# Reordering the tail of a GRU, attention and mixture-of-experts block

**Trace summary.** The page is one execution under the profiler, slowest core; times in us unless marked ns, Lnnn a source line. Parts: engine busy times, 40 slices in busy tenths (PEclk is TensorE's granted clock), DMA queues, the critical chain, the costliest instruction groups (busy, mean ns, idle before and its releaser), DMA issues.

```text
span 413.2 us, 14035 instructions
## 1 busy us (share of the span) xinstructions
PE 377.3 (91%) x5664; PEld 271.9 (66%) x5664; DVE 324.8 (79%) x691; ACT 204.2 (49%) x378; POOL 231.0 (56%) x184
## 2 busy tenths in 40 slices
PE   8777788889996999999999999999997978999995
PEld 3655567765654566666665665666666676888884
DVE  2444444446799999999999999999999876978886
ACT  1346666647776166165273471661656334344332
POOL 9335666665899659859859679499693000000000
PEclk9999999999999999999999999999999889999999
DMA  7940000002010100301201102001000000000000
GB/s 235 442 186 0 0 2 1 0 2 103 2 53 2 52 0 0 102 0 32 69 0 60 41 0 76 25 0 51 2 2 0 2 2 3 1 27 8 18 25 25
DMA packets 5974, 17.06 MB, mean 41 GB/s; under 512 B 960, under 2 KB 2368, under 8 KB 5568
## 3 DMA queue, kind: packets, MB, share of 16 engines
q1 hardware_dynamic: 5808, 16.49, 11.5%
q10 hardware_dynamic: 144, 0.26, 0.2%
HBM read 15.70 MB, written 1.05 MB: 41 GB/s over the span
## 4 chain that ended last, share of the span: by engine, by line
PE 69%; DVE 18%; ACT 5%; issue 3%; DMA 2%; POOL 0%; SPq 0%; DVEq 0%; POOLq 0%
PE ps_qk L352 9%; PE ps_qk L353 9%; PE ps_qk L354 9%; PE ps_o L477 7%; PE ps_s L461 6%; PE ps_o L375 5%; PE ps_o L352 5%; PE ps_o L353 5%; PE ps_o L354 5%; PE ps_s L352 3%; PE ps_s L353 3%; PE ps_s L354 3%; DVE p_bd L903 2%; DMA w_gru<-w_hh_dram 2%; DVE stateT L851 2%
## 5 line engine op out<-in xcount | busy, mean ns | idle before, releaser
L1143 POOL TENSOR_TENSOR arena<-arena 128x1024 f32<-128x1024 f32 x32 | 75.3, 2364 | 42.1 <-DVE arena L870 42.0
L677 ACT COPY k_bd<-arena 32x1024 f32<-32x1024 f32 x64 | 66.8, 1044 | 7.1 <-POOL arena L1143 6.3
L352 PE MATMUL ps_qk<-hs_hi,w_lo 128*128 128x512 f16 (+2 forms) x184 | 53.2, 316 | 0.9 <-POOL hs_lo L1121 0.9
L353 PE MATMUL ps_qk<-hs_lo,w_hi 128*128 128x512 f16 (+2 forms) x184 | 53.0, 314 | 0.0
L354 PE MATMUL ps_qk<-hs_hi,w_hi 128*128 128x512 f16 (+2 forms) x184 | 53.0, 314 | 0.0
L903 DVE STREAM_TRANSPOSE p_bd<-soft 32x512 f32<-32x512 f32 x64 | 44.9, 702 | 1.0
L866 DVE TENSOR_TENSOR arena<-ps_qk,tab 128x1024 f32<-128x1024 f32 x30 | 36.6, 1218 | 6.9 <-PE ps_qk L354 6.9
L477 PE MATMUL ps_o<-p_bd,v_s 128*64 128x128 f32 x512 | 33.1, 285 | 5.0 <-DVE o_lo L914 4.2
L375 PE MATMUL ps_o<-w_gru,stateT 128*32 128x128 f32 x512 | 20.6, 278 | 17.8 <-DVE stateT L851 17.2
L832 DVE SCALAR_TENSOR_TENSOR cand<-reset,ps_o 128x64 f32<-128x64 f32 x32 | 7.1, 220 | 37.8 <-ACT reset L636 37.8
L694 ACT COPY v_s<-ps_o 128x512 f32<-128x512 f32 x32 | 18.8, 586 | 36.4 <-PE ps_o L354 36.4
(11 more groups left out here) (138 smaller groups left out, 979.1 us busy)
## 6 DMA issues: line engine op xcount, KB each, us to landing
raw_qk<-w_qk_dram SPq DMA_DIRECT2D x6, 512.0 KB, 3.3
arena<-w_first_dram SPq DMA_DIRECT2D x1, 2520.0 KB, 16.1
arena<-w_first_dram SPq DMA_DIRECT2D x1, 2100.0 KB, 20.5
raw_v<-w_v_dram SPq DMA_DIRECT2D x7, 256.0 KB, 2.5
raw_o<-w_o_dram SPq DMA_DIRECT2D x7, 256.0 KB, 2.6
w_gru<-w_conv_dram SPq DMA_DIRECT2D x1, 1024.0 KB, 4.8
out_dram<-arena SPq DMA_DIRECT2D x4, 256.0 KB, 2.2
w_gru<-w_ih_dram SPq DMA_DIRECT2D x1, 768.0 KB, 6.8
```

The source lines that it names most:

```text
L352: pe.matmul(ps, a_lo, b_hi, start=first, stop=False)
L353: pe.matmul(ps, a_hi, b_lo, start=False, stop=False)
L677: last = nc.scalar.copy(k_bd[rows, :, half * BH:(half + 1) * BH, h, :], k_s[rows, :, half * BH:(half + 1) * BH, :])
L1143: nc.gpsimd.tensor_tensor(into, both[:, 0], both[:, 1], ALU.add).then_inc(qk_rotated, 1)
```

**Starting point.**

- time, median of 3: 414.36 us
- profiled execution, its own time: 414.99 us
- its span: 413.2 us, granted clock 0.991
- PE busy: 377.3 us (91%)
- DVE busy: 324.8 us (79%)
- ACT busy: 204.2 us (49%)
- POOL busy: 231.0 us (56%)
- chain that ended last: PE 69%, DVE 18%, ACT 5%, issue 3%, DMA 2%

**Reference program.**

```python
x = x + attention(gru(cond, x))            # 32 heads of 64, x is (32, 32, 256)
y = causal_depthwise_conv(x, w=cond) + b   # 32 taps, one weight per sequence and channel
logits = y @ router_w.T                    # 1024 tokens, 8 experts
vals, idx = top_k(logits, 2)
share = softmax(vals)
hidden = silu(y @ w1[e]) * (y @ w2[e])     # every expert e for every token
expert_out = hidden @ w3[e]
x = x + sum(share * expert_out[idx])
```

**Change tried.** Five things change. Both `turn_residual` calls stand before the first convolution, and ScalarE copies the residual out before it takes the heads of `y`. VectorE turns the second channels' first half before it takes the tail of the first channels' second half. The experts' outputs go around four PSUM banks (`sums`), two in `ps_o` and two in `ps_qk`, so that `contract` waits for the combination of four experts before instead of two. The routing product comes after the second expert's `expand`, and VectorE's routing is cut into four parts spread over the experts that follow, with the first combinations moved back by up to two experts. The last quarter is stored tile by tile, each tile after its own last combination.

```diff
+        def sums(e):
+            return ps_o[:, e % 4, :] if e % 4 < 2 else ps_qk[:, e % 4, :]
...
-            with sp.Fori(0, QUARTERS) as n:
+            with sp.Fori(0, QUARTERS - 1) as n:
...
+            for q in range(QTILES):
+                sp.wait_ge(tile_done, q + 1)
+                sp.dma_start(out[QUARTERS - 1, q], out_f[:, (QUARTERS - 1) * QTILES + q, :]).then_inc(stored, 16)
...
             pe.wait_ge(x2_updated, 4 * GROUPS + 2)
             turn_residual(0)
+            pe.wait_ge(x2_updated, 4 * GROUPS + 4)
+            turn_residual(1).then_inc(residual_turned, 1)
             pe.wait_ge(conv_bd_act, 2)
             pe.wait_ge(conv_bd_dve, CB - 1)
             convolve(0)
-            pe.wait_ge(x2_updated, 4 * GROUPS + 4)
-            turn_residual(1).then_inc(residual_turned, 1)
             convolve(1)
...
                     expand(n, e)
-                    if first and e == 0:
+                    if first and e == 1:
                         route_tokens()
                         pe.wait_ge(residual_ready, 2)
                     if not (first and e < 2):
                         pe.wait_ge(hidden_split, n * EXPERTS + (e - 1))
-                        if not (first and e < 4):
-                            pe.wait_ge(combined, n * EXPERTS + (e - 3))
+                        if not (first and e < 6):
+                            pe.wait_ge(combined, n * EXPERTS + (e - 5))
                         contract((e - 2) % EXPERTS)
...
+            take_residual(0)
+            take_residual(1)
             head_y(0, 0)
             head_y(0, 1)
-            take_residual(0)
             head_y(1, 0)
             head_y(1, 1)
-            take_residual(1)
...
             turn_y(0, 0)
             turn_y(0, 1)
             tail_y(0, 0)
+            turn_y(1, 0)
             tail_y(0, 1)
-            turn_y(1, 0)
+            tail_y(1, 0)
             turn_y(1, 1)
-            tail_y(1, 0)
             tail_y(1, 1)
...
+            def first_quarter():
+                hidden(0, 0, True)
+                tail_hidden(0, 0)
+                hidden(0, 1, True)
+                tail_hidden(0, 1)
+                find_top()
+                hidden(0, 2, True)
+                find_places()
+                tail_hidden(0, 2)
+                hidden(0, 3, True)
+                share()
+                tail_hidden(0, 3)
+                choose()
+                combine(0, 0, 1, True)
+                hidden(0, 4, True)
+                combine(0, 1, 2, True)
+                tail_hidden(0, 4)
+                hidden(0, 5, True)
+                combine(0, 2, 3, True)
+                tail_hidden(0, 5)
+                combine(0, 3, 4, True)
+                for e in range(6, EXPERTS):
+                    hidden(0, e, True)
+                    combine(0, e - 2, e - 1, True)
+                    tail_hidden(0, e)
...
+            combine(QUARTERS - 1, EXPERTS - 2, TOTAL - 1, False)
+            dve.wait_ge(contracted, TOTAL)
+            dve.wait_ge(combined, TOTAL - 1)
+            for q in range(QTILES):
+                tile = (QUARTERS - 1) * QTILES + q
+                nc.vector.scalar_tensor_tensor(out_f[:, tile, :], sums(EXPERTS - 1)[:, q * DIM:(q + 1) * DIM],
+                                               pick[:, tile, 2, EXPERTS - 1:EXPERTS], out_f[:, tile, :],
+                                               ALU.mult, ALU.add).then_inc(tile_done, 1)
```

More of the change, by code:

```diff
@@ L56 @@
 QTILES = QT // P
+TOTAL = QUARTERS * EXPERTS
 HALF_FIRST = ((0, 0), (0, 1), (1, 0), (1, 1))
@@ L299, in block_kernel @@
         combined = sem("combined")
+        tile_done = sem("tile_done")
         stored = sem("stored")
@@ L344, in _ @@
                     .then_inc(stored, 16)
-            sp.wait_ge(stored, 16 * QUARTERS)
+            for q in range(QTILES):
+                sp.wait_ge(tile_done, q + 1)
+                sp.dma_start(out[QUARTERS - 1, q], out_f[:, (QUARTERS - 1) * QTILES + q, :]).then_inc(stored, 16)
+            sp.wait_ge(stored, 16 * (QUARTERS - 1 + QTILES))
         @block.tensor
@@ L566, in contract @@
                 for q in range(QTILES):
-                    mm = three(ps_o[:, e % 2, q * DIM:(q + 1) * DIM],
+                    mm = three(sums(e)[:, q * DIM:(q + 1) * DIM],
                                hid_hi[:, e % 2, q * P:(q + 1) * P], hid_lo[:, e % 2, q * P:(q + 1) * P],
@@ L618, in _ @@
                 pe.wait_ge(hidden_split, at + 1)
-                pe.wait_ge(combined, at - 1)
+                pe.wait_ge(combined, at - 3)
                 contract(e)
@@ L793, in quarter @@
                 for e in range(EXPERTS):
+                    silu(n, e, first)
                     if first and e == 2:
@@ L797, in quarter @@
                             .then_inc(odds_ready, 1)
-                    silu(n, e, first)
                     head_hidden(n, e, first)
@@ L1029, in find_top, with find_places @@
                     .then_inc(margin_ready, 1)
+            def find_places():
                 for q in range(TILES):
@@ L1033, in find_top, with share @@
                 nc.vector.tensor_copy(top_f[:, :, :], top_at[:, :, :]).then_inc(top_cast, 1)
-            def choose():
+            def share():
                 dve.wait_ge(odds_ready, 1)
@@ L1041, in choose @@
                     .then_inc(shares_ready, 1)
+            def choose():
                 dve.wait_ge(top_cast, 1)
@@ L1078, in combine @@
                     row = out_f[:, tile, :].rearrange("p o c -> p (o c)")
-                    last = nc.vector.scalar_tensor_tensor(row, ps_o[:, e % 2, q * DIM:(q + 1) * DIM],
+                    last = nc.vector.scalar_tensor_tensor(row, sums(e)[:, q * DIM:(q + 1) * DIM],
                                                           pick[:, tile, 2, e:e + 1].rearrange("p o c -> p (o c)"), row,
@@ L1082, in combine @@
                 last.then_inc(combined, 1)
-            def quarter(n, first=False):
+            def first_quarter():
[23 more added lines that the diff above has]
+                    tail_hidden(0, e)
@@ L1085, in quarter @@
+            def quarter(n):
                 for e in range(EXPERTS):
-                    hidden(n, e, first)
-                    if first and e == 2:
-                        choose()
+                    hidden(n, e, False)
                     if e >= 2:
-                        combine(n, e - 2, n * EXPERTS + (e - 1), first)
-                    elif not first:
+                        combine(n, e - 2, n * EXPERTS + (e - 1), False)
+                    else:
                         combine(n - 1, EXPERTS + e - 2, n * EXPERTS + (e - 1), False)
@@ L1094, in quarter @@
                     tail_hidden(n, e)
-                    if first and e == 0:
-                        find_top()
-            quarter(0, first=True)
+            first_quarter()
             with dve.Fori(1, QUARTERS) as n:
                 quarter(n)
-            for e in range(EXPERTS - 2, EXPERTS):
-                combine(QUARTERS - 1, e, (QUARTERS - 1) * EXPERTS + (e + 1), False)
+            combine(QUARTERS - 1, EXPERTS - 2, TOTAL - 1, False)
+            dve.wait_ge(contracted, TOTAL)
```

**Effect.** Change in run time: -1.1%.

The kernel after takes 409.66 us, median of four runs (408.97 to 410.9), the kernel before 414.34 us (413.93 to 415.25): a ratio of 0.9887, 95% interval 0.9859 to 0.9916, or 4.68 us gained. The prediction said 2.95. The change is clear of the noise.

The account below looks back on a forecast made before the run. The prediction took TensorE to pace the kernel after the attention stage. Gains of 2.25 (front), 0.4 (routing) and 0.3 (end) sum to 2.95 us, taking 414.36 to about 411.4 us, range 410.5 to 412.7.

Parts of the forecast that it names:

- the transposes off the chain: Front: second residual transposes, moved from between the convolutions into TensorE's empty stretch before them, take 2.25 us off the chain.
- the routing: Ahead of the second expert: spreading VectorE's clustered work saves restarts after short waits, 0.1 to 0.5 us, taken as 0.4.
- the stores: End: a store per tile halves what is left to move after the last combination, about 0.3 us.
- the starting point of the sum: Whole kernel before the change: 414.36 us, from which the predicted gains were taken.
- The danger that the prediction named: First experts: moved transposes shift the clock's fall there, six us at half speed give 3 us back, 414.5 us; no separate chance.
- The four banks, at nothing: Long expert loop: TensorE is always busy, so four PSUM banks remove a wait nobody is waiting in; no gain.

**Why the gain was larger than predicted.**

The prediction had the right direction and the right main cause, and a sum that was too small: 2.95 us (2.25 for the transposes off the chain, 0.4 for the routing, 0.3 for the stores) against a measured 4.68.

**The step that failed** is the starting point of the sum. It took the 414.36 us and the one profile as the kernel's settled state and had no term for the code ahead of the change, whose clock falls in some executions and not in others. That fall alone is 1.66 us of the difference between the two profiles. At equal counts of it the kernels differ by 3.7 us, so about 1.0 us of the 4.68 goes with that fall; whether by chance, or because the change makes it rarer, stays open. Of its own terms the stores were mis-sized most, 0.55 us instead of 0.3.

**Main cause: the front.** The second residual transposes stood between the two convolutions, and every expert waits for the second one. Moved into the stretch in which TensorE had nothing to do, they left the chain: the first expert starts 17.09 us after the last attention tail instead of 19.30. With the front alone put back, and the rest of the change kept, the kernel took 412.97 us against 410.6 with the whole change (both with an idle stretch of the attention filled with other products), and the transposes were on the chain again with 2.99 us. The new order of VectorE and ScalarE around them shows no share of its own: from the last product of the convolution to the first expert it is 2.62 us with the old order and with the new one.

**The transposes' price, 2.25 us, was right for the one execution that it was read from, and low on average.** The prediction put all of it down to the transposes' place; a part is the fallen clock in which they ran. In three profiles with the old order they took 2.24, 2.44 and 2.99 us; the first expert came after 19.30, 19.50 and 19.98 us. After the empty 2.8 us ahead of the convolution the granted clock stood at 0.50, the lower of the two levels (1.2 GHz), and went back to 2.4 GHz while the transposes ran: over them it was 0.83, 0.75 and 0.60 in the three profiles. With that stretch filled by eleven other products it was 1.00, they took 1.87 us, and the first expert came after 18.82 us: the clock is 0.5 to 1.2 us of the front, the place 1.7 us. (That kernel took 413.56 us against 414.41, a difference that is not clear of the noise.) In 33 executions the kernel before never had a mean clock above 0.996; the kernel after had 0.999 or 1.000 in six of nine. The danger that the prediction named, a fall shifted into the experts at a price of 3 us, did not come: the clock from 344 to 356 us is 1.00. (By its own terms that case adds up to 414.4 us, not to the 414.5 that it names.)

**What the sum had no term for: the difference between executions ahead of the change.** In the code that both kernels share, the clock falls in some executions after TensorE has had nothing to do for 2.0 to 2.2 us, at 128 us in three of the eight profiles and at 320 us in two, and 32 products then take 2.96 to 3.63 instead of 1.97 us. The profile of before had this fall and was read as the kernel's normal state. An execution whose mean clock shows one more fall takes 1.5 us longer in either kernel. Judged by their mean clock, 19 of 33 executions of the kernel before had it, and three of nine of the kernel after (one of the first four, and those four gave the measured 409.66). Executions with equally many such falls differ by 3.7 us, which is the change's own worth; the other microsecond of the 4.68 goes with the falls. For the four executions behind the 414.34 us no clock is on record, so their falls were not counted. Nor did filling the stretch at 318 us in the kernel before make it faster (ratio 0.9999): the fall was gone there and had come at 128 us. The Trainium skill says of this, in "TensorE: Matmul & The Clock Gate", section "Part 1: The HAM clock gate", that the monitor's window is free-running and that the point of transition is therefore different from run to run. The traces agree in so far as the same idle 2.19 us was followed by a clock of 0.58 in one execution and of 1.00 in another; that the window is the reason is not shown by any run here. Whether three of nine against 19 of 33 is chance, or the change makes the fall rarer, stays open.

**Routing, 0.4 us: right.** From the first expert to the last combination it is 65.21 us in three profiles with the whole change, instead of 65.68 before, 0.47 less. It comes from where the prediction put it, the restarts after short waits: in the first quarter two products of the kernel before start 0.28 and 0.18 us late, and none do after. No run puts the routing back alone, and ScalarE's `Tanh` for the shares, which moved behind the third expert's `silu`, is part of the same 0.47 us.

**The four banks, at nothing: right for the long loop, wrong for the first quarter.** The prediction saw in them the removal of "a wait that nobody is waiting in". In the long loop that holds with the new order too: with two banks put back TensorE was busy 44.00 of 44.00 us from 356 to 400 us. But spreading the routing moves the first combinations back, and then two banks do hold TensorE up. With two banks and the new order it waited 1.68 us for the first combination, and the stage took 67.05 us, 1.4 more than before the change (one execution, in a stage whose length repeats within 0.01 us elsewhere). In this order of the routing the 0.47 us cannot be had without them.

**Per-tile stores, 0.3 us: about half of what they brought.** From the last combination's start to the end it is 3.11 and 3.15 us in two profiles with the new stores, 3.69 and 3.68 us in two with the single one: 0.55 us. The first store can start after the first tile, and each of the two smaller transfers lands in 1.8 instead of 2.2 us. That is 0.4 us; where the remaining 0.15 us comes from is not shown.

So with the falls ahead of the change left out: about 2.5 (front, the mean of the three profiles against 17.05) + 0.47 + 0.55 = 3.5 us by the traces, and 3.7 by the executions' times.

**What to carry to other kernels.**

Compare two profiles first where the code is the same: a difference there does not come from what the change does behind it, and may be one between executions. Work that is ready early but stands between two links of the chain belongs into the stretch where the engine waits anyway; it leaves the chain, and here it kept TensorE's clock up too (1.00 over the convolution, where it was 0.50). And judge a buffer by the order in which it will be used: one that no wait needs today may be what the rest of the change stands on.

**What was not expected of the hardware.**

The small products of the convolution hardly felt the fallen clock: 96 of them, 32 columns each, started over 2.54 us at a granted clock of 0.50 (334.03 to 336.57 us before the change) and over 2.38 us at 1.00 (338.83 to 341.21). Larger ones did: 32 products of 128 columns in 32-bit floats took 3.63 us instead of 1.97. So the fall ahead of the convolution was paid for by the transposes behind it.

A fall is not tied to one place. With the stretch at 318 us filled by nine products the attention half behind it ran in 1.97 us, and the same execution had a fall at 128 us; the kernel's time did not change (ratio 0.9999, interval 0.9972 to 1.0025).
